# Adapter matrices A and B loaded ahead of the first packed words, a warm-up of 14 matmuls, and the first unpacking behind the value chain

## The chip, the cores and the metric

One NeuronCore of a Trainium2 chip runs the kernel. The metric is device time in microseconds (us). A profiled execution also has a span: the time from its first to its last instruction. The engines are called PE (TensorE, with PEld for its weight loads), DVE (VectorE), ACT (ScalarE), POOL (GpSimd) and SP (SyncE, which here only issues DMAs).

## What is computed

`x` has 8 batches of 256 tokens of 1024 features, in f32. Each batch names an adapter. The result is `x` plus a quantised layer applied to that adapter's output:

```python
Bx  = jnp.einsum('bni,bri->bnr', x, B[ids])        # rank 16
out = jnp.einsum('bnr,bor->bno', Bx, A[ids])
idx = interleave(weight_packed >> 4, weight_packed & 15)
W   = centroids[idx] * repeat(scales, 64)          # 1024 x 1024
y   = x + jnp.einsum('bsk,ok->bso', out, W)
```

## The kernel before

The kernel never forms `out`. It decodes W in 16 steps of 128 x 512 weights, multiplies each by the gathered A (`asel`) into a small matrix M (eight batches times 16 ranks are 128 rows), and multiplies M with `Bx`.

**The start.** SP and ACT issue the loads, each on a queue of its own. `load_words` (L171) loads the packed words of some steps to the four groups of 32 partitions, one DMA for a group: SP issues groups 0 and 1, ACT groups 2 and 3. Piece 0 is steps 0 and 1 (64 KB for a group), piece 1 steps 2 to 7 (192 KB), piece 2 the rest (256 KB). SP's order (L191 to L200) is the centroids, words of piece 0, two copies of the scales, A, words of piece 1, four chunks of x, words of piece 2, four chunks of x. ACT's order (L238 to L243) is the constants, the ids, words of piece 0, the third copy of the scales, B, words of piece 1.

POOL zeroes a tile (L281), adds up small constants, and splits the scales into three bf16 parts (L291 to L301). PE runs 11 matmuls of 128 x 512 zeros as a warm-up (L498), waits for `sel`, the one-hot selection of adapters (L502), then gathers A and B: for each of the two, eight chunks of 128 x 128 f32 times `sel` (L503 to L508). An f32 matmul shows as two instructions, so this gather is 16 instructions for A and 16 for B. ACT copies the two results from PSUM to `asel` and `bsel` (L253, L256).

DVE makes the 16 values from the centroids in a chain of small operations (L361 to L402), each waiting for the one before through the helper `stage` (L313). From L391 on, `stage` takes `code_of`: then one quarter of the first pair's codes is unpacked from the words (L323) between the operation and the wait. POOL makes the lookup table from `chosen` (L304). After `value` (L401), DVE compares the codes of steps 0 and 1 with the values (L405, L406).

**The steps.** Each step's codes are matched to the four values of a partition group. DVE makes three of the four matches (L336, 0.81 us each), and ACT makes the fourth in two passes (`dist` L219, `match` L223); in steps 0, 4, 8 and 12 (`ALONE`) DVE makes all four. ACT waits for the codes (`s_code`), and for `bsel` to be copied, before its first `dist`, that of step 1. PE looks up the weights (L441), spreads the scales (L469), and projects with `asel` (L455); ACT copies the spread scales from PSUM (L230); DVE multiplies weights and scales (L347). In between, PE makes `Bx` in steps 1 to 6 (L477) and the results `y` from step 8 on (L492), to which DVE adds x (L354).

The order is written out by hand: each engine runs its own list, and waits on semaphores. The change touches only the issue order of SP and ACT, the length of the warm-up, and the place of the first four unpackings in DVE's list. DVE runs its list in order, so what is behind a waiting instruction waits as well.

Of the kernel before, what the change touches and what calls it, by code (L numbers as in the profile page):

```python
# [5 lines left out]
P = 128  # L6
# [11 lines left out]
GROUPS = 4  # L18
CPG = CODES // GROUPS
# [23 lines left out]

Y_AT = {8: (0,), 9: (1,), 10: (2,), 11: (3,), 13: (4,), 14: (5,)}

WARM_UP = 11


XP = 3
# [33 lines left out]
def build(nc, xT, ids, A, Bn, packed, cent, scales, consts, pattern, scratch, outT):  # L83
    ctx = ExitStack()
    with ctx:  # L85
# [85 lines left out]
        def load_words(queue, piece, groups):  # L171

            u0, u1 = PIECES[piece]
            for g in groups:
                queue.dma_start(words[g * KK:(g + 1) * KK, u0:u1, :], packed[:, u0:u1, :]).then_inc(s_pk[piece], 16)
# [10 lines left out]
        @block.sync  # L186
        def _(sp):
            def load_x(c):
                sp.dma_start(x_sb[:, c, :], xT[c * P:(c + 1) * P, :]).then_inc(s_x[c], 16)

            sp.dma_start(cent_sb[:, :], cent).then_inc(s_cent, 16)  # L191
            load_words(sp, 0, (0, 1))
            load_scales(sp, (0, 1))
            sp.dma_start(an_sb[:, :], A).then_inc(s_a, 16)
            load_words(sp, 1, (0, 1))
            for c in range(4):
                load_x(c)
            load_words(sp, 2, (0, 1))
            for c in range(4, CH):
                load_x(c)  # L200
            y_out = outT.rearrange("(c q) t -> q c t", q=P)
            for i in range(2 * CH):
                c, n = i // 2, i % 2 * HALF
                sp.wait_ge(s_res, i + 1)
                sp.dma_start(y_out[:, c, n:n + HALF], x_sb[:, c, n:n + HALF]).then_inc(s_out, 16)
            sp.wait_ge(s_out, 16 * 2 * CH)

        @block.scalar
        def _(act):
            J = CPG - 1  # L210

            def compare(step):
                par, slot = step // 2 % 2, step % 2
                act.wait_ge(s_code, 4 * (step // 2) + 4)
                if step >= 2:
                    act.wait_ge(s_rec, step - 1)
                if fourth_by_scalar(step) > 1:
                    act.wait_ge(s_fourth, fourth_by_scalar(step) - 1)
                nc.scalar.activation(dist[:, :], code[:, par, slot].rearrange("p n q u o -> p (n q u o)"), ACT.Abs,  # L219
                                     bias=ncode[:, J:J + 1]).then_inc(s_dist, 1)  # L220
                copy_scales(step - 1)
                act.wait_ge(s_dist, fourth_by_scalar(step))
                nc.scalar.activation(match[:, slot, J].rearrange("p n q o -> p (n q o)"), dist[:, :], ACT.Relu,  # L223
                                     bias=value[:, J:J + 1], scale=nvalue[:, 0:1]).then_inc(s_fourth, 1)

            def copy_scales(step):
                act.wait_ge(s_sps, step + 1)
                if step >= 2:
                    act.wait_ge(s_w, step - 1)
                nc.scalar.activation(scale_sb[:, step % 2, :], ps[:, scale_bank(step), :], ACT.Copy).then_inc(s_scp, 1)  # L230

            def copy_m(qt):
                act.wait_ge(s_m, ST * (qt + 1))
                if qt >= 2:
                    act.wait_ge(s_y, 4 * (qt - 1))
                nc.scalar.activation(m_sb[:, qt % 2, :], ps[:, M_BANK, 0:OQ], ACT.Copy).then_inc(s_mc, 1)  # L236

            act.dma_start(con[:, :], consts).then_inc(s_con, 16)  # L238
            act.dma_start(ids_sb[:, :], ids.partition_broadcast(P)).then_inc(s_ids, 16)
            load_words(act, 0, (2, 3))  # L240
            load_scales(act, (2,))
            act.dma_start(bn_sb[:, :], Bn).then_inc(s_b, 16)
            load_words(act, 1, (2, 3))  # L243
            act.wait_ge(s_con, 16)
            nc.scalar.activation(ncode[:, :], con[:, C_CODE:C_CODE + CPG], ACT.Copy, scale=-1.0).then_inc(s_ncode, 1)  # L245
            act.wait_ge(s_ncode, 1)
            act.wait_ge(s_own, 1)
            for q in range(2):
                nc.scalar.activation(pick_row[:, :, q, :], con[:, C_RANK:C_RANK + STEPS].unsqueeze(2)
                                     .broadcast_to([P, STEPS, P // 2]), ACT.Copy, scale=own[:, q:q + 1]).then_inc(s_pick, 1)  # L250

            act.wait_ge(s_ag, 1)
            nc.scalar.activation(asel[:, :, :].rearrange("p c n -> p (c n)"),  # L253
                                 ps[:, Y_BANK:Y_BANK + 2, :].rearrange("p b n -> p (b n)"), ACT.Copy).then_inc(s_asel, 1)
            act.wait_ge(s_bg, 1)
            nc.scalar.activation(bsel[:, :, :].rearrange("p c n -> p (c n)"),  # L256
                                 ps[:, Y_BANK + 2:Y_BANK + 4, :].rearrange("p b n -> p (b n)"), ACT.Copy).then_inc(s_bsel, 1)
            act.wait_ge(s_value, 1)
            nc.scalar.activation(nvalue[:, :], value[:, J:J + 1], ACT.Copy, scale=-1.0).then_inc(s_nvalue, 1)
            act.wait_ge(s_nvalue, 1)  # L260
            for step in range(STEPS):
                if step == 2:
                    load_words(act, 2, (2, 3))
                if step not in ALONE:
                    compare(step)
                elif step:
                    copy_scales(step - 1)
                if step == max(BX_AT) + 1:
                    act.wait_ge(s_own, 1)
                    act.wait_ge(s_bx, 1)  # L270
                    for b in range(BPG):
                        nc.scalar.activation(bxs[:, b * SEQ:(b + 1) * SEQ], ps[:, BX_BANK, b * SEQ:(b + 1) * SEQ],
                                             ACT.Copy, scale=own[:, b:b + 1]).then_inc(s_bxs, 1)
                if step % ST == 1 and step > ST:
                    copy_m(step // ST - 1)
            copy_scales(STEPS - 1)
            copy_m(QTS - 1)
# [32 lines left out]
        def _(dve):  # L310
            count = [0]

            def stage(*instructions, code_of=None):  # L313
                for ins in instructions:
                    count[0] += 1
                    ins.then_inc(s_dve, 1)
                if code_of:
                    unpack_one(0, *code_of)
                dve.wait_ge(s_dve, count[0])

            def unpack_one(pair, nib, u):
                src = words[:, pair * 2:pair * 2 + 2, :].rearrange("p u (q i) -> p u q i", q=2)
                return nc.vector.tensor_scalar(code[:, pair % 2, :, nib, :, u, :], src, 8 * u + 4 * (1 - nib), 15,  # L323
                                               ALU.logical_shift_right, ALU.bitwise_and).then_inc(s_code, 1)

            def unpack(pair):
                if pair in (1, 4):
                    dve.wait_ge(s_pk[1 if pair == 1 else 2], 16 * GROUPS)
                for nib in range(2):
                    for u in range(SUB):  # L330
                        unpack_one(pair, nib, u)
# [18 lines left out]
            def add_x(c, h):  # L350
# [36 lines left out]
            stage(nc.vector.scalar_tensor_tensor(exact[:, :, :], mants, 128.0, back[:, :, :], ALU.mult, ALU.is_equal))  # L387

            stage(nc.vector.scalar_tensor_tensor(liked[:, :, :], exact[:, :, :], float(NMU), pref, ALU.mult, ALU.add))
            dve.wait_ge(s_pk[0], 16 * GROUPS)  # L390
            stage(nc.vector.tensor_reduce(best[:, :], liked[:, :, :].rearrange("p t j -> p j t"), AX.X, ALU.max), code_of=(0, 0))  # L391
            stage(nc.vector.tensor_tensor(pick[:, :, :], liked[:, :, :],
                                          best[:, :].unsqueeze(1).broadcast_to([P, NMU, CPG]), ALU.is_equal), code_of=(0, 1))
            stage(nc.vector.tensor_tensor(picked[:, :, :, :], half[:, :, :, :],
                                          pick[:, :, :].unsqueeze(1).broadcast_to([P, PARTS + 1, NMU, CPG]), ALU.mult), code_of=(1, 0))
            nc.vector.tensor_reduce(chosen[:, :, :], picked[:, :, :, :].rearrange("p k t j -> p k j t"), AX.X,
                                    ALU.add).then_inc(s_chosen, 1)
            unpack_one(0, 1, 1)
            dve.wait_ge(s_chosen, 1)

            nc.vector.scalar_tensor_tensor(value[:, :], chosen[:, PARTS, :], 2.0 ** -8, power[:, :], ALU.mult,  # L401
                                           ALU.mult).then_inc(s_value, 1)  # L402
            dve.wait_ge(s_value, 1)
            dve.wait_ge(s_code, 4)
            compare(0)  # L405
# [169 lines left out]
```

## Time and profile before

| | us |
|---|---|
| median of the runs shown (two: 103.24 and 105.0) | 104.12 |
| profiled execution, device time | 103.45 |
| its span | 101.6 |
| PE busy | 81.9 (81%) |
| DVE busy | 84.0 (83%) |
| ACT busy | 63.6 (63%) |

The profiled execution's time lies 1.85 us above its span. Busy times are sums over the span; as several engines are busy at once and the kernel has stages with different limits, they say little about which engine sets the end of a stage. "PEclk" is the granted clock of TensorE: 1.00 is 2.4 GHz, 0.50 is 1.2 GHz.

### The profile page before, as it was taken

What the parts mean: (1) busy time and instruction counts of PE and PEld (TensorE: products, weight loads), DVE (VectorE), ACT (ScalarE), POOL (GpSimd) and SP (SyncE); (2) the same over time, 40 slices, a digit from 0 to 9 for tenths busy, and PEclk for the clock granted to TensorE, in tenths of its full rate; (3) what the DMA queues carried; (4) which work ended last, traced back from release to release, by engine and by line L of the source; (5) the groups of instructions that cost most, each with busy time, mean ns of one, the idle gap of its engine ahead of it and who ended that gap; (6) DMA issues with size and microseconds to landing.
All of it is one profiled execution on the core that took longest, in us unless ns stands there. A gap on an engine that the chain in (4) does not pass through costs nothing.

```text
span 101.6 us, 1881 instructions
## 1 busy us (share of the span) xinstructions
PE 81.9 (81%) x763; PEld 38.5 (38%) x763; DVE 84.0 (83%) x138; ACT 63.6 (63%) x53; POOL 5.8 (6%) x13
## 2 busy tenths in 40 slices
PE   6930499767889999999999999994899999998000
PEld 2300498223344453535455253532244534462000
DVE  0699999264889999497989999999999999862950
ACT  0292005999999798998489999809701899801000
POOL 1179300000000000000000000000000000000000
PEclk9998558999999999999999999999957999999975
DMA  1789999999999992000000037360555400973496
GB/s 55 212 302 313 265 374 419 416 351 229 242 252 348 413 406 110 0 6 0 0 0 0 10 123 290 132 281 0 218 192 237 185 0 0 385 302 145 166 408 252
DMA packets 4905, 20.42 MB, mean 201 GB/s; under 512 B 961, under 2 KB 1089, under 8 KB 3745
## 3 DMA queue, kind: packets, MB, share of 16 engines
q1 hardware_dynamic: 4128, 18.49, 50.0%
q10 hardware_dynamic: 768, 1.82, 6.2%
q8 instruction: 6, 0.10, 0.4%
q14 instruction: 3, 0.02, 0.1%
HBM read 11.92 MB, written 8.39 MB: 200 GB/s over the span
## 4 chain that ended last, share of the span: by engine, by line
PE 33%; DVE 28%; ACT 13%; issue 10%; DMA 8%; SPq 2%; DVEq 1%; ACTq 0%
DVE x_sb L354 11%; DVE match L336 11%; PE ps L441 10%; DMA an_sb<-A 8%; PE ps L477 7%; PE ps L455 6%; ACT match L223 6%; PE ps L506 6%; DVE code L323 4%; ACT dist L219 4%; DVE w_sb L347 3%; ACT scale_sb L230 3%; PE ps L492 3%; PE ps L469 2%; DVEq L85 1%
## 5 line engine op out<-in xcount | busy, mean ns | idle before, releaser
L336 DVE TENSOR_SCALAR match<-code,con,value 128x2048 bf16<-128x2048 uint16 x52 | 38.9, 809 | 0.0
L441 PE MATMUL ps<-match,table 128*32 128x512 bf16 x512 | 32.2, 393 | 0.2 <-ACT match L223 0.2
L219 ACT ACTIVATE dist<-code,ncode 128x2048 bf16<-128x2048 uint16 x12 | 24.0, 2002 | 5.1 <-PE ps L441 3.7
L223 ACT ACTIVATE match<-dist,value,nvalue 128x2048 bf16<-128x2048 bf16 x12 | 25.0, 2084 | 0.0
L441 PEld LDWEIGHTS ps<-match,table 128*32 128x32 f16 x512 | 13.5, 99 | 20.7 <-issue 5.2
L354 DVE TENSOR_TENSOR x_sb<-ps,x_sb 128x1024 f32<-128x1024 f32 x16 | 18.7, 1220 | 3.1 <-PE ps L492 3.1
L455 PE MATMUL ps<-w_sb,asel 128*128 128x256 f32 x64 | 18.1, 407 | 0.0
L347 DVE TENSOR_TENSOR w_sb<-ps,scale_sb 128x512 f32<-128x512 f32 x16 | 11.0, 689 | 7.5 <-ACT scale_sb L230 4.9
L455 PEld LDWEIGHTS ps<-w_sb,asel 128*128 128x128 f32 x64 | 11.0, 192 | 7.8 <-issue 6.8
L492 PE MATMUL ps<-bxs,m_sb 32*128 32x512 f32 x64 | 11.9, 633 | 2.3 <-DVE x_sb L354 1.8
L323 DVE TENSOR_SCALAR code<-words 128x1024 uint16<-128x1024 uint16 x32 | 11.9, 430 | 0.0
L230 ACT ACTIVATE scale_sb<-ps 128x512 f32<-128x512 f32 x16 | 9.3, 581 | 0.0
L469 PE MATMUL ps<-scale_parts,pick_row 96*128 96x512 bf16 x16 | 6.2, 385 | 3.2 <-ACT scale_sb L230 3.1
L506 PE MATMUL ps<-sel,an_sb 128*128 128x128 f32 x16 | 3.8, 429 | 5.7 <-DMA an_sb<-A 5.7
L477 PE MATMUL ps<-x_sb,bsel 128*32 128x512 f32 x64 | 8.1, 601 | 0.0
L236 ACT ACTIVATE m_sb<-ps 128x256 f32<-128x256 f32 x4 | 1.5, 381 | 9.1 <-PE ps L455 9.1
L492 PEld LDWEIGHTS ps<-bxs,m_sb 32*128 32x128 f32 x64 | 3.8, 183 | 7.2 <-issue 4.5
L506 PEld LDWEIGHTS ps<-sel,an_sb 128*128 128x128 f32 x16 | 3.5, 330 | 6.6 <-issue 6.6
L499 PE MATMUL ps<-zeros 128*128 128x512 bf16 x11 | 4.9, 632 | 1.0 <-POOL zeros L281 1.0
L253 ACT ACTIVATE asel<-ps 128x1024 f32<-128x1024 f32 x1 | 1.0, 1025 | 7.1 <-PE ps L506 7.1
L245 ACT ACT_TABLE_LOAD x1 | 1.3, 1283 | 4.5 <-issue 4.5
L469 PEld LDWEIGHTS ps<-scale_parts,pick_row 96*128 96x128 bf16 x16 | 1.6, 97 | 5.8 <-ACT scale_sb L230 5.1
(44 smaller groups left out, 26.0 us busy)
## 6 DMA issues: line engine op xcount, KB each, us to landing
x_sb<-xT SPq DMA_DIRECT2D x8, 1024.0 KB, 21.7
outT<-x_sb SPq DMA_DIRECT2D x16, 512.0 KB, 2.8
an_sb<-A SPq DMA_DIRECT2D x1, 512.0 KB, 8.4
bn_sb<-B ACTq DMA_DIRECT2D x1, 512.0 KB, 8.6
words<-packed SPq DMA_DIRECT2D x2, 256.0 KB, 19.1
words<-packed ACTq DMA_DIRECT2D x2, 256.0 KB, 11.0
words<-packed SPq DMA_DIRECT2D x2, 192.0 KB, 7.7
words<-packed ACTq DMA_DIRECT2D x2, 192.0 KB, 9.0
```

Of the source, the lines that this page charges most:

```text
L219: nc.scalar.activation(dist[:, :], code[:, par, slot].rearrange("p n q u o -> p (n q u o)"), ACT.Abs, bias=ncode[:, J:J + 1]).then_inc(s_d ...
L223: nc.scalar.activation(match[:, slot, J].rearrange("p n q o -> p (n q o)"), dist[:, :], ACT.Relu, bias=value[:, J:J + 1], scale=nvalue[:, ...
L230: nc.scalar.activation(scale_sb[:, step % 2, :], ps[:, scale_bank(step), :], ACT.Copy).then_inc(s_scp, 1)
L323: return nc.vector.tensor_scalar(code[:, pair % 2, :, nib, :, u, :], src, 8 * u + 4 * (1 - nib), 15, ALU.logical_shift_right, ALU.bitwise_ ...
L336: nc.vector.tensor_scalar(match[:, slot, j].rearrange("p n q o -> p (n q o)"), code[:, par, slot].rearrange("p n q u o -> p (n q u o)"), c ...
L347: nc.vector.tensor_tensor(w_sb[:, slot, :], ps[:, W_BANK[slot], :], scale_sb[:, slot, :], ALU.mult).then_inc(s_w, 1)
L354: nc.vector.tensor_tensor(dst, ps[:, bank:bank + 2, :].rearrange("p b n -> p (b n)"), dst, ALU.add).then_inc(s_res, 1)
L441: last = nc.tensor.matmul(ps[t * KK:(t + 1) * KK, W_BANK[slot], :], table[:, j, k, :], match[:, slot, j, nib, q, :], start=(j == 0 and k = ...
L455: last = nc.tensor.matmul(m, asel[:, s * SUB + u, :], w_sb[:, slot, u * OQ:(u + 1) * OQ], start=(s == 0 and u == 0), stop=(s == ST - 1 and ...
L477: last = nc.tensor.matmul(ps[g * GR:(g + 1) * GR, BX_BANK, :], bsel[:, c, g * GR:(g + 1) * GR], x_sb[:, c, g * TG:(g + 1) * TG], start=(c ...
L492: y = nc.tensor.matmul(ps[:, y_banks(c) + g, :], m_sb[rows, qt % 2, c % CPQ * P:(c % CPQ + 1) * P], bxs[rows, :], start=True, stop=True)
L506: last = nc.tensor.matmul(ps[:, bank + c // 4, (c % 4) * BR:(c % 4 + 1) * BR], natural[:, c * P:(c + 1) * P], sel[:, :], start=True, stop= ...
```

## The change

A and B move ahead of the words of piece 0 on SP's and ACT's queue, behind the scales. The warm-up has 14 matmuls in place of 11. The four unpackings of the first pair, until now between operations of the value chain, stand behind `value`, and the wait for their words with them.

```diff
-WARM_UP = 11
+WARM_UP = 14
...
             sp.dma_start(cent_sb[:, :], cent).then_inc(s_cent, 16)
-            load_words(sp, 0, (0, 1))
             load_scales(sp, (0, 1))
             sp.dma_start(an_sb[:, :], A).then_inc(s_a, 16)
+            load_words(sp, 0, (0, 1))
             load_words(sp, 1, (0, 1))
...
             act.dma_start(ids_sb[:, :], ids.partition_broadcast(P)).then_inc(s_ids, 16)
-            load_words(act, 0, (2, 3))
             load_scales(act, (2,))
             act.dma_start(bn_sb[:, :], Bn).then_inc(s_b, 16)
+            load_words(act, 0, (2, 3))
             load_words(act, 1, (2, 3))
...
-            def stage(*instructions, code_of=None):
+            def stage(*instructions):
                 for ins in instructions:
                     count[0] += 1
                     ins.then_inc(s_dve, 1)
-                if code_of:
-                    unpack_one(0, *code_of)
                 dve.wait_ge(s_dve, count[0])
...
-            dve.wait_ge(s_pk[0], 16 * GROUPS)
-            stage(nc.vector.tensor_reduce(best...), code_of=(0, 0))
-            stage(nc.vector.tensor_tensor(pick...), code_of=(0, 1))
-            stage(nc.vector.tensor_tensor(picked...), code_of=(1, 0))
+            stage(nc.vector.tensor_reduce(best...))
+            stage(nc.vector.tensor_tensor(pick...))
+            stage(nc.vector.tensor_tensor(picked...))
             nc.vector.tensor_reduce(chosen...).then_inc(s_chosen, 1)
-            unpack_one(0, 1, 1)
             dve.wait_ge(s_chosen, 1)
             nc.vector.scalar_tensor_tensor(value...).then_inc(s_value, 1)
+            dve.wait_ge(s_pk[0], 16 * GROUPS)
+            unpack(0)
             dve.wait_ge(s_value, 1)
             dve.wait_ge(s_code, 4)
             compare(0)
```

## Rows read from the trace of the kernel before

**Rows 1.** The chain that ended last, in order: start us, us, what

```profile
3.03 8.39 DMA an_sb<-A
...
11.56 5.94 PE ps L506 x32
...
18.67 2.00 ACT dist L219
...
30.77 1.00 PE ps L477 x8
```

**Rows 2.** Timeline of PE, 0 to 18 us: start, us, instruction, idle before

```profile
0.99 4.88 PE L499 MATMUL ps<-zeros 128*128 128x512 bf16 x11 [0.99 <-POOL zeros L281]
11.56 3.75 PE L506 MATMUL ps<-sel,an_sb 128*128 128x128 f32 x16 [5.69 <-DMA an_sb<-A]
15.11 2.38 PE L506 MATMUL ps<-sel,bn_sb 128*128 128x128 f32 x16
```

**Rows 3.** Windows: us, busy PE, PEld, DVE, ACT, POOL, then PEclk, DMA share, GB/s

```profile
8.00:10.00 2.00, 0.00 (x0) 0.00 (x0) 2.00 (x4) 0.23 (x1) 1.85 (x3) 0.79 1.06 299
10.00:12.00 2.00, 0.44 (x2) 0.47 (x3) 1.96 (x6) 0.00 (x0) 0.99 (x2) 0.50 1.06 270
...
14.00:16.00 2.00, 2.00 (x12) 2.00 (x11) 2.00 (x4) 0.65 (x1) 0.00 (x0) 0.50 0.98 406
16.00:18.00 2.00, 2.00 (x25) 1.63 (x28) 2.00 (x5) 0.85 (x2) 0.00 (x0) 1.00 1.06 442
```

**Rows 4.** Timeline of DVE, 16 to 28 us

```profile
17.05 1.42 DVE L323 TENSOR_SCALAR code<-words 128x1024 uint16<-128x1024 uint16 x4
21.26 0.69 DVE L347 TENSOR_TENSOR w_sb<-ps,scale_sb 128x512 f32<-128x512 f32 x1 [2.79 <-ACT scale_sb L230]
21.87 2.25 DVE L336 TENSOR_SCALAR match<-code,con,value 128x2048 bf16<-128x2048 uint16 x3
25.84 0.69 DVE L347 TENSOR_TENSOR w_sb<-ps,scale_sb 128x512 f32<-128x512 f32 x1 [1.72 <-ACT scale_sb L230]
```

**Rows 5.** Timeline of the DMA issues, 1 to 4 us: start, us, queue

```profile
1.18 0.88 SPq L175 DMA_DIRECT2D words<-packed  x2
...
2.10 0.89 SPq L180 DMA_DIRECT2D scale_f<-scales  x2
2.60 0.44 ACTq L180 DMA_DIRECT2D scale_f<-scales  x1
3.03 0.42 SPq L194 DMA_DIRECT2D an_sb<-A  x1
3.08 0.45 ACTq L242 DMA_DIRECT2D bn_sb<-B  x1
```

**Rows 6.** DMA issues, by narrow windows of the issue time: KB, us to landing

```profile
words<-packed SPq DMA_DIRECT2D x1, 192.0 KB, 6.7
...
x_sb<-xT SPq DMA_DIRECT2D x1, 1024.0 KB, 12.2
words<-packed SPq DMA_DIRECT2D x1, 192.0 KB, 8.8
words<-packed ACTq DMA_DIRECT2D x1, 192.0 KB, 10.3
...
x_sb<-xT SPq DMA_DIRECT2D x2, 1024.0 KB, 29.6
```

**Rows 7.** Timeline of DVE, 11 to 12 us

```profile
11.36 0.58 DVE L401 SCALAR_TENSOR_TENSOR value<-chosen,power 128x4 f32<-128x4 f32 x1
11.98 0.81 DVE L336 TENSOR_SCALAR match<-code,con,value 128x2048 bf16<-128x2048 uint16 x1
```

**Rows 8.** Timeline of POOL, 5 to 12 us

```profile
5.66 0.61 POOL L292 CAST scale_parts<-scale_f 96x512 bf16<-96x512 f32 x1 [1.74 <-DMA scale_f<-scales]
...
11.26 0.67 POOL L304 TENSOR_TENSOR table<-con,chosen 128x256 f16<-128x256 f32 x1 [0.94 <-DVE chosen L396]
```

**Rows 9.** The page, part 5: costliest groups, the line of x times B

```profile
L477 PE MATMUL ps<-x_sb,bsel 128*32 128x512 f32 x64 | 8.1, 601 | 0.0
```

More of the change, by code:

```diff
@@ L389, in _ @@
             stage(nc.vector.scalar_tensor_tensor(liked[:, :, :], exact[:, :, :], float(NMU), pref, ALU.mult, ALU.add))
-            dve.wait_ge(s_pk[0], 16 * GROUPS)
-            stage(nc.vector.tensor_reduce(best[:, :], liked[:, :, :].rearrange("p t j -> p j t"), AX.X, ALU.max), code_of=(0, 0))
+            stage(nc.vector.tensor_reduce(best[:, :], liked[:, :, :].rearrange("p t j -> p j t"), AX.X, ALU.max))
             stage(nc.vector.tensor_tensor(pick[:, :, :], liked[:, :, :],
-                                          best[:, :].unsqueeze(1).broadcast_to([P, NMU, CPG]), ALU.is_equal), code_of=(0, 1))
+                                          best[:, :].unsqueeze(1).broadcast_to([P, NMU, CPG]), ALU.is_equal))
             stage(nc.vector.tensor_tensor(picked[:, :, :, :], half[:, :, :, :],
-                                          pick[:, :, :].unsqueeze(1).broadcast_to([P, PARTS + 1, NMU, CPG]), ALU.mult), code_of=(1, 0))
+                                          pick[:, :, :].unsqueeze(1).broadcast_to([P, PARTS + 1, NMU, CPG]), ALU.mult))
             nc.vector.tensor_reduce(chosen[:, :, :], picked[:, :, :, :].rearrange("p k t j -> p k j t"), AX.X,
                                     ALU.add).then_inc(s_chosen, 1)
-            unpack_one(0, 1, 1)
             dve.wait_ge(s_chosen, 1)
```

## The prediction

> **What bounds the kernel now.** The page's busy times come first: PE, DVE and ACT are each busy for well over half of the span, so no single engine bounds the whole. The next view is the chain that ended last, in order of time, and of it the start, where the change lies. It begins with the load of A, issued at 3.03 us and landed 8.39 later, at 11.42 [rows 1]. Then PE gathers A and B in 32 matmuls, 5.94 us, to 17.50. ACT copies `bsel` and makes `nvalue`, and its first `dist` starts at 18.67, that is 1.17 after the gather. From there ACT's passes of steps 1 to 3 are the chain, and at 30.77 PE takes over with the products of x. So up to about 30 us every microsecond that the gather ends earlier reaches the end of the kernel, as long as nothing else is late by then.
>
> The timeline of PE shows what the gather waits for and at what speed it runs. The warm-up ends at 0.99 + 4.88 = 5.87, then PE is idle for 5.69 us until A is there [rows 2]. The windows show the granted clock: it falls inside 8 to 10 us (0.79 as a mean), is 0.50 up to 16, and 1.00 from 16 on [rows 3]. A's 16 matmuls take 15.11 - 11.56 = 3.55 us, all at the lower level (1.2 GHz), 0.222 each. B's start at 15.11; up to 16.0 four of them run at 0.222, and the other 12 take the 1.49 us to 17.49, 0.124 each, at the upper level (2.4 GHz). So the gather would take 32 x 0.124 = 3.97 us at the upper level throughout, and 32 x 0.222 = 7.1 at the lower.
>
> The third view is DVE's timeline behind the start. It unpacks the second pair at 17.05 to 18.47, waits 2.79 us for ACT's `scale_sb`, multiplies at 21.26, makes three matches, and waits again for 1.72 before 25.84 [rows 4]. That is the room which DVE has before it becomes the late one.
>
> **The loads.** On SP two DMAs of words (0.88 us of issue) stood ahead of the scales and A. Without them the scales are issued at 1.18 in place of 2.10, and A at 2.10 in place of 3.03: 0.93 earlier [rows 5]. On ACT the third scales and B move up by the same two places, by some 0.95. What A gains at its landing is bounded below by nothing: at 10 to 12 us the DMA engines are fully busy at 270 GB/s [rows 3], and if the slowest of them sets A's landing by all that it has to carry, the order changes little. Above it is bounded by the issue and the transfer together: 256 KB of words no longer lie ahead of A and B, which at 270 GB/s are 0.97, so 0.93 + 0.97 = 1.9. I take 0.95, the issue alone, because it moves everything that A's landing hangs on by one amount: A then lands at 10.47.
>
> By the Trainium skill, "DMA: Bandwidth & Descriptors", section "Queues, rings and completion order", loads of one queue need not complete in order, as each is split over several DMA engines and is done when the last of these is. The trace agrees: words issued at 3.50, behind A, took 6.7 us and landed at 10.2, ahead of A's 11.42 [rows 6]. By that rule A's place in the queue buys less than its issue time, and the gain here would be between 0 and 0.95.
>
> **The warm-up.** Its 11 matmuls took 4.88 us, 0.44 each, which is 512 columns at the 1.2 GHz level (the clock column says 1.00 there, but the spacing doesn't bear that out). Three more cost 3 x 0.44 = 1.3 us, or half of it if the clock has risen by then. So the warm-up ends at 6.5 to 7.2, well ahead of A at 10.47: it delays nothing. What it changes is the idle time before the gather, 5.69 us now and 10.5 - 7.2 = 3.3 to 10.5 - 6.5 = 4.0 then. Before, the clock fell during the idle time, between 8 and 10 us, and the gather's first 16.0 - 11.56 = 4.44 us ran at the lower level. With the shorter idle time the part of the gather at the lower level is somewhere between none and all of those 4.44 us. Between these lie 5.94 - 3.97 = 1.97 us of gather time, so the gain is 0 to 1.97; I take 1.0, the middle, for want of a row that is nearer to one end.
>
> **The unpacking.** Four unpackings in a row take 1.42 [rows 4]. They leave the chain that makes the values, so `value`, which starts at 11.36 now [rows 7], can only come earlier; POOL's splitting, which starts at 5.66 when the scales land [rows 8], moves forward too, and holds DVE's small operations up at other places. I take `value` done at 10.9, between 11.94 (no gain) and 10.5 (1.42 less). The table (0.67 on POOL) follows `chosen` as before, so it is not later than now.
>
> Behind `value` now stand the wait for the words of piece 0, the four unpackings, and then everything on DVE. These words land behind A and B. They can't land much after the words of piece 1, which stand behind them in both queues and landed at 12.8 (SP, 8.8 after issue) and 14.3 (ACT, 10.3) [rows 6]. As they are a quarter of A's and B's bytes, I take 0.8 after A, 11.3. Then the unpackings end at 12.75, and `compare(0)` starts at 12.8 in place of 11.98 [rows 7]: 0.8 later, with bounds of 12.4 (words there when `value` is done) and 14.3 + 1.5 = 15.8.
>
> This is hidden. DVE makes seven matches and the second pair's unpackings and would be ready for the first multiplication at 18.47 + 0.8 = 19.3; ACT's `scale_sb`, with the gain of 1.95, is ready at 21.26 - 1.95 = 19.3, which leaves DVE no wait there. The next wait, 1.72 before 25.84 [rows 4], is untouched, as it is behind ACT and ACT runs on. So DVE may be late by 2.79 + 1.72 = 4.5 us against now before the kernel is later than now, and by 2.5 before the gain of 1.95 is cut. If that cover is gone each microsecond costs one. ACT's first `dist` needs the codes (12.8) and `bsel` (1.17 after the gather, later than that), so it stays with the gather. The first look-up needs the four matches of step 0, at 12.8 + 4 x 0.74 = 15.8, about when the gather ends, and nothing on the chain waits for it until ACT has done its first `dist`.
>
> **The sum.** 103.45 (the profiled execution, 1.85 above its span) minus 0.95 for the landing and 1.0 for the clock is 101.5. The profiled execution lies 0.7% under the median of 104.12, and within the runs shown (103.24 to 105.0). Behind 30 us the whole moves forward: PE never waited for x [rows 9], and x's last two chunks, 29.6 us after an issue at about 10 [rows 6], are there at 40.7 and needed in step 6: four steps behind the product at 30.77 [rows 1], which belongs to step 2, at 4.58 us each (21.26 to 25.84 [rows 4]), so near 49.
>
> **Rivals.**
> 1. The clock stays at its upper level through the whole gather, since the idle time is now short. For it: the idle time shrinks by a third, and the clock fell only in the second half of the old one. Against it: it fell well ahead of 10 us, and A is expected behind that. The time is 103.45 - 0.95 - 1.97 = 100.5.
> 2. The clock is no better than before: it falls in the idle time and the gather runs 4.44 us at the lower level. For it: the warm-up ends well before A in any case. The time is 103.45 - 0.95 = 102.5. By the Trainium skill, "TensorE: Matmul & The Clock Gate", section "What's actually happening", the moment at which the clock rises differs between executions of one kernel by its place at the start. One trace can't show that; by it single executions of the changed kernel would fall on this case, the forecast and rival 1 alike.
> 3. A lands no earlier, as the DMA engines are full from 8 us on [rows 3] and its slowest engine carries as much as before. The gather starts at 11.5, idle time is 4.4 to 5.0, the clock falls. The time is 103.4.
> 4. Slower: the words of piece 0 come late and hold up all of DVE. Were they as late as the first chunk of x, which stands behind them and landed at 16.6 (issue at 4.44 and 12.2) [rows 6], the unpackings would end at 18.1 and `compare(0)` start 6.2 later than now. Of this 4.5 is covered, so the cost is 1.7 and the time 105.2. It decides from a `compare(0)` at 16.5 on. Against it: the words of piece 1, behind them as well, were there by 14.3.
>
> **How the numbers follow.** The forecast (gain 1.4 to 2.6, so 100.9 to 102.1) has 0.36, rival 1 0.25, rival 2 0.22, rival 3 0.11, rival 4 0.06. The range leaves out the tail of rival 1 in which A lands earlier by all of 1.9 as well (99.6) and most of rival 4: 100.0 to 103.5. Two per cent, about what a measurement of this kernel can tell from no change, is 2.08 us of the median, so the border is 102.0, or 101.4 if the profiled execution is the truer reference. Rival 1 and about two thirds of the forecast lie under it: 0.25 + 0.24 = 0.49. Slower by over 2% is a part of rival 4 and what was overlooked, 0.05; within 2% is the rest, 0.46.
>
> **What would show it.** Right: A lands at 10 to 10.9, the first gather matmul follows at once, the 32 end near 15.4 to 15.6, ACT's first `dist` starts near 16.7, the words of piece 0 are waited for after `value` for less than 1 us, and DVE's wait before its first multiplication is nearly gone while ACT's chain to 30 us has the same intervals. Wrong: a gather that starts at 11.5 or takes 5.9 us again; `compare(0)` after 14.5; or a gain at the first `dist` that is no longer there at 30 us, because DVE, PE or x became late in between.

## The result and the profile after

The changed kernel takes 100.17 us as the median of 11 runs (98.68 to 102.49), the kernel before 104.53 of 10 (103.24 to 105.1). The ratio is 0.952 (95% interval 0.945 to 0.959). The forecast was 101.5: a gain of 1.95 us, where the medians show 4.4. The profiled execution takes 99.41 with a span of 97.6, so 4.0 of span are gone. Between executions the kernel before spreads by 2%, so kernels that were measured at different times are compared by medians and profiles here. Ratios are taken over the executions in the faster of two states alone, so a ratio need not be the quotient of the medians beside it.

The chain that ended last shows where the 4.0 us went (start us, us, what; it answers to [rows 1]):

```profile
2.10 5.82 DMA an_sb<-A
...
8.06 5.45 PE ps L504 x32
...
14.68 2.00 ACT dist L219
...
26.78 0.99 PE ps L475 x8
```

A lands at 7.92 in place of 11.42: 3.5 us earlier, of which the issue explains 0.93. The gather takes 5.45 in place of 5.94, another 0.49. ACT's first `dist` starts 3.99 earlier, PE's second product of x (step 2) 3.99 earlier, and the span ends 4.0 earlier. From the first `dist` to the end the span is as long as before, 82.9 us.

The timeline of PE shows that the idle time shrank from 5.69 [rows 2] to 2.01 us, where 3.3 to 4.0 were reckoned: A came earlier than forecast. The warm-up too ended earlier, at 6.05 in place of 6.5 to 7.2. The windows answer to [rows 3]:

```profile
0.99 5.06 PE L497 MATMUL ps<-zeros 128*128 128x512 bf16 x14 [0.99 <-POOL zeros L281]
...
8.06 3.61 PE L504 MATMUL ps<-sel,an_sb 128*128 128x128 f32 x16 [2.01 <-DMA an_sb<-A]
...
11.46 2.03 PE L504 MATMUL ps<-sel,bn_sb 128*128 128x128 f32 x16
```

```profile
8.00:10.00 2.00, 1.94 (x10) 1.97 (x11) 1.91 (x3) 0.47 (x1) 1.47 (x2) 0.55 1.07 336
10.00:12.00 2.00, 2.00 (x13) 2.00 (x13) 1.97 (x6) 0.29 (x1) 0.87 (x1) 0.59 1.00 324
12.00:14.00 2.00, 2.00 (x26) 1.59 (x28) 1.89 (x4) 1.20 (x2) 0.00 (x0) 1.00 1.00 414
```

The clock still fell, now just as the gather began, and was low for all of A's 16 matmuls but the first. So here the shorter idle time did not keep the clock up.

DVE's timeline answers to [rows 4, 7]. The unpackings follow `value` without a wait for the words, `compare(0)` starts at 12.21 (11.98 before, 12.8 in the forecast), the first wait of 2.79 is gone, and of the second 0.37 is left:

```profile
10.17 0.16 DVE L397 SCALAR_TENSOR_TENSOR value<-chosen,power 128x4 f32<-128x4 f32 x1
10.25 1.86 DVE L321 TENSOR_SCALAR code<-words 128x1024 uint16<-128x1024 uint16 x4
12.21 5.15 DVE L334 TENSOR_SCALAR match<-code,con,value 128x2048 bf16<-128x2048 uint16 x7
...
18.62 0.68 DVE L345 TENSOR_TENSOR w_sb<-ps,scale_sb 128x512 f32<-128x512 f32 x1
...
21.85 0.69 DVE L345 TENSOR_TENSOR w_sb<-ps,scale_sb 128x512 f32<-128x512 f32 x1 [0.37 <-ACT scale_sb L230]
```

The DMA engines differ most from 4 to 6 us. The same window, first of the kernel before and then of the changed one (the last three columns are the clock, the DMA share and GB/s):

```profile
4.00:6.00 2.00, 1.87 (x5) 0.41 (x3) 1.83 (x11) 1.48 (x2) 0.34 (x1) 1.00 0.70 202
```

```profile
4.00:6.00 2.00, 2.00 (x8) 0.65 (x6) 1.79 (x11) 1.24 (x1) 0.85 (x2) 1.00 1.04 406
```

Before, they moved half as much in that time (202 GB/s against 406), at a busy share of 70% against 104%.

### The profile page after: what moved, and what is told of

Its sections match the earlier page's. It is cut to its first block, busy times and chain, and to the rows that moved or that the text cites. A ratio compares the mean times of both kernels' runs of the same rounds, so it can differ in the third digit from the quotient of the medians.

```text
span 97.6 us, 1886 instructions
## 1 busy us (share of the span) xinstructions
PE 81.9 (84%) x766; PEld 37.9 (39%) x766; DVE 83.8 (86%) x138; ACT 63.5 (65%) x53; POOL 5.9 (6%) x13
## 3 DMA queue, kind: packets, MB, share of 16 engines
HBM read 11.92 MB, written 8.39 MB: 208 GB/s over the span
## 4 chain that ended last, share of the span: by engine, by line
PE 34%; DVE 29%; ACT 14%; issue 10%; DMA 6%; SPq 1%; DVEq 1%; ACTq 0%
DVE x_sb L352 11%; DVE match L334 11%; PE ps L439 11%; PE ps L475 7%; PE ps L453 6%; ACT match L223 6%; DMA an_sb<-A 6%; PE ps L504 6%; DVE code L321 4%; ACT dist L219 4%; DVE w_sb L345 3%; ACT scale_sb L230 3%; PE ps L490 3%; PE ps L467 2%; DVEq L85 1%
## 5 line engine op out<-in xcount | busy, mean ns | idle before, releaser
L439 PE MATMUL ps<-match,table 128*32 128x512 bf16 x512 | 32.7, 395 | 0.3 <-ACT match L223 0.2
L439 PEld LDWEIGHTS ps<-match,table 128*32 128x32 f16 x512 | 13.2, 99 | 21.7 <-issue 5.6
L497 PEld LDWEIGHTS ps<-zeros 128*128 128x128 bf16 x14 | 1.7, 131 | 3.8 <-issue 2.5
```

What stands on the lines that cost most here:

```text
L439: last = nc.tensor.matmul(ps[t * KK:(t + 1) * KK, W_BANK[slot], :], table[:, j, k, :], match[:, slot, j, nib, q, :], start=(j == 0 and k = ...
```

## The experiments

**Which of the three edits it is.** Each edit was made alone, and the warm-up was taken back in the changed kernel.

```diff
 # order_only: the kernel before, with
-            load_words(sp, 0, (0, 1))
             load_scales(sp, (0, 1))
             sp.dma_start(an_sb[:, :], A)
+            load_words(sp, 0, (0, 1))
 # and the same for ACT's queue
```

> The kernel before with the new load order alone (11 warm-up matmuls, unpackings still inside the value chain). Theory, the order makes the gain: A lands near 7.9 us as in the changed kernel, the gather starts at once, and nearly the whole gain is there; the chain now waits for the words (landing 9.4 to 9.9), which puts compare(0) near 13.2 and costs 0.3 to 0.6 of it: ratio 0.955 to 0.965. Rival, the unpacking or the warm-up makes it: A lands at 10.5 to 11.4 and the ratio is 0.98 to 1.00.

```diff
 # unpack_only: the kernel before, with
-    unpack_one(0, *code_of)     # inside stage
+    unpack(0)                   # behind value, with its wait for the words
```

> The kernel before with the first four unpackings behind value alone (old load order, 11 warm-up matmuls). Theory, the order makes the gain: A still lands near 11.4, the first dist near 18.7, ratio 0.995 to 1.005, with DVE's wait before its first multiplication changed by less than 1 us. Rival, the value chain sets the start of the steps: ratio 0.98 or less.

```diff
 # warm_only: the kernel before, with
-WARM_UP = 11
+WARM_UP = 14
```

> The kernel before with 14 warm-up matmuls alone. Theory, the order makes the gain: A lands near 11.4, the clock still falls in the idle time of over 4 us, gather 5.5 to 6 us, ratio 0.995 to 1.00. Rival, the clock makes the gain: the gather takes 4 us and the ratio is 0.98.

```diff
 # after_warm11: the changed kernel, with
-WARM_UP = 14
+WARM_UP = 11
```

> The changed kernel with 11 warm-up matmuls again. Theory, the order makes the gain and the warm-up next to nothing: A lands near 7.9, the gather takes 5.4 to 6 us, ratio 0.95 to 0.957. Rival, the warm-up is worth what the forecast took (1.0 us): the gather takes 6.5 to 7.1 us and the ratio is 0.962 to 0.97.

The kernel before, measured beside these four, had a median of 103.88. The order alone gave 100.19 (ratio 0.974, 0.965 to 0.983). By its median that is as good as the whole change's 100.17. The ratio is weaker than the whole change's 0.952, and its interval does not clear a gain of 2%, so the profile has to decide: order_only's span is 97.8 against 97.6, A lands at 8.1 and the first `dist` starts at 14.89, against 7.9 and 14.68. The unpacking alone gave 104.36 (1.016, 1.004 to 1.027) and the warm-up alone 104.28 (1.015, 1.000 to 1.031): no gain, if anything a loss. The changed kernel with 11 warm-up matmuls gave 100.97 (0.972, 0.940 to 1.003), within the spread of the changed kernel. The gathers of the order alone, then of the unpacking alone, in PE's timeline:

```profile
8.27 2.64 PE L506 MATMUL ps<-sel,an_sb 128*128 128x128 f32 x16 [2.39 <-DMA an_sb<-A]
...
10.70 3.00 PE L506 MATMUL ps<-sel,bn_sb 128*128 128x128 f32 x16
```

```profile
12.72 3.75 PE L504 MATMUL ps<-sel,an_sb 128*128 128x128 f32 x16 [7.88 <-DMA an_sb<-A]
16.26 2.46 PE L504 MATMUL ps<-sel,bn_sb 128*128 128x128 f32 x16
```

With the new order and 11 matmuls the gather lasts from 8.27 to 13.70, 5.43 us; after_warm11's lasts from 9.13 to 14.55, 5.42. With 14 it took 5.45. So no gain of the three added matmuls is seen, and the 0.49 us of the gather belong to the order too. In order_only the chain's wait for the words moved `compare(0)` only to 12.40, not to 13.2.

**Why A lands so early.** The kernels below change what stands ahead of A on its queue, when it is issued, and what follows it.

```diff
 # sp_only: the changed kernel, ACT's queue as before
-            load_scales(act, (2,)); B; load_words(act, 0, (2, 3))
+            load_words(act, 0, (2, 3)); load_scales(act, (2,)); B
 # act_only: the mirror, SP's queue as before
 # new_order_held: the changed kernel, with
+            sp.wait_ge(s_con, 16)       # ahead of A
+            act.wait_ge(s_con, 16)      # ahead of B
 # old_order_apart: the kernel before, group g of piece 0 with
-    packed[:, u0:u1, :]
+    packed[:, 2 * g:2 * g + 2, :]
 # old_order_alone: the kernel before, with
+            sp.wait_ge(s_a, 16)         # behind the issue of A
+            act.wait_ge(s_a, 16)        # behind the issue of B
 # thin_ahead, one_ahead: the changed kernel, half of piece 0's words back ahead of the scales
+            load_words(sp, 0, (0, 1), (0, 1))    # thin_ahead: step 0 of both groups
+            load_words(sp, 0, (0,))              # one_ahead: one of SP's two groups
```

> The changed kernel with ACT's queue in the old order (words, scales, B), SP's in the new one. Question: why A's load took 8.4 to 9.6 us from its issue in the old order and 5.8 to 6.9 in the new one, where only its issue (0.93 us) was reckoned with. Theory 1, words just ahead on the same queue slow A's own transfer: A takes 5.8 to 7 us here and B, behind words on ACT, 8 or more. Theory 2, what counts is the bytes ahead on both queues together: A takes 7 to 8 and B about the same.

> The mirror: SP's queue in the old order, ACT's in the new one. Theory 1: A takes 8.4 to 9.6 us again, and the first dist is as late as before (18.5 to 20). Theory 2: A takes 7 to 8.

> The changed kernel, but A and B are issued only when the constants have landed, near 3.3 us, with no words ahead of them. Theory 1: what is ahead counts, not the clock time of the issue, so A takes 5.8 to 7 us from its issue and lands at 9.1 to 10.3. Theory 3, a later issue runs into something that slows the DMA engines from 4 to 7 us whatever is ahead: A takes 8 us or more and lands after 11.3.

> The kernel before, but the four partition groups load the words of piece 0 from four different places of the packed words (steps 0 and 1, 2 and 3, 4 and 5, 6 and 7), so that no two DMAs of that piece read the same bytes; for groups 1 to 3 steps 0 and 1 are thus computed from other words. Theory 1a, four reads of the same 64 KB hold up the DMA engines: A takes 5.8 to 7 us from its issue and lands by 10. Theory 1b, it is their number and place in the queue: A takes 8.4 to 9.6 again.

> The kernel before, with everything behind A and B on both queues (words of piece 1, x) held back until A has landed. Question: are A and B slow in the old order by what is ahead of them or by what follows them? Theory, what is ahead: A takes 8 us or more from its issue again. Rival, what follows takes the DMA engines from the engine that is last with A: A takes 5 to 6.5 us. In both cases the whole is later than the kernel before by some us, since x and the words start late, so only A's landing counts.

> The changed kernel, but the words of step 0 (half of piece 0, again two DMAs on each queue, of 32 KB each) stand ahead of the scales as in the old order, and those of step 1 behind A and B. So as many DMAs lie ahead of A as in the old order, with half the bytes of words. If the number of loads ahead counts: A takes 8.3 to 9.6 us from its issue near 3.03. If their bytes count: A takes 7 to 7.7.

> The changed kernel, but one DMA of words (64 KB) on each queue stands ahead of the scales, the other behind A and B: half the number and half the bytes. If each load ahead costs A by its own: A takes 7 to 7.7 us from its issue near 2.57, landing at 9.6 to 10.3. If two loads are needed to hold it up (or none costs more than its issue): A takes 5.8 to 6.6, landing at 8.4 to 9.2.

The rows of the DMA issues (KB, us from issue to landing) of sp_only, act_only and new_order_held:

```profile
an_sb<-A SPq DMA_DIRECT2D x1, 512.0 KB, 4.6
bn_sb<-B ACTq DMA_DIRECT2D x1, 512.0 KB, 7.3
```

```profile
an_sb<-A SPq DMA_DIRECT2D x1, 512.0 KB, 8.7
```

```profile
an_sb<-A SPq DMA_DIRECT2D x1, 512.0 KB, 5.2
```

With the issue times of the timelines, all kernels side by side. A load of scales has the size and shape of a words load of piece 0, 64 KB to 32 partitions:

| | ahead of A on SP, besides the centroids | A issued at | took | landed at |
|---|---|---|---|---|
| before | 2 words, 2 scales | 3.03 | 8.4 | 11.4 |
| unpack_only, warm_only | the same | 3.02, 3.03 | 9.6, 9.2 | 12.6, 12.2 |
| old_order_apart | the same, other bytes for each group | 3.03 | 8.3 | 11.3 |
| act_only | the same (ACT: scales only) | 3.03 | 8.7 | 11.7 |
| old_order_alone | the same, nothing behind A | 3.03 | 7.3 | 10.3 |
| thin_ahead | 2 words of half size, 2 scales | 3.03 | 6.6 | 9.6 |
| one_ahead | 1 load of words, 2 scales | 2.57 | 5.2 | 7.8 |
| changed, order_only | 2 scales | 2.10 | 5.8, 6.0 | 7.9, 8.1 |
| after_warm11, after_warm20 | 2 scales | 2.10 | 6.9, 6.6 | 9.0, 8.7 |
| after_timed, warm20_timed | 2 scales | 2.10 | 6.4, 5.9 | 8.5, 8.0 |
| new_order_held | 2 scales, and a wait | 3.41 | 5.2 | 8.6 |
| sp_only, sp_only_timed | 2 scales (ACT: words and scales) | 2.10 | 4.6, 5.3 | 6.7, 7.4 |
| ab_first | nothing | 1.17 | 5.6 | 6.7 |

The held kernel shows how little the time of the issue counts: issued 1.31 us later than in the changed kernel, and later than in the kernel before, A still lands at 8.6, within the 7.9 to 9.0 of the new order. So the time of the issue is worth 0.7 us of these 1.31 at most, and the order itself about 2.8 (8.6 against 11.4). sp_only and act_only show that it is the order on A's own queue. B does as A does: 7.3 and 7.8 behind words on ACT, 6.1 without. Reading the same bytes four times is not the reason (8.3 with bytes apart).

Two things change together on that queue. The words leave the place ahead of A; and since they now stand behind it, the first load of x (1 MB) is issued 2.1 to 2.8 us after A, where it was 1.4 in the old order (1.7 in act_only). Only old_order_alone parts the two: with nothing behind it A took 7.3, 1.0 to 2.3 less than in the others of the old order. As far as one execution can show it, that much is due to what follows, and the rest, 0.4 to 2.1 us above the 5.2 to 6.9 of the changed and the held kernel, to what stands ahead.

It is above all the end of A that is late. Its load counts the semaphore up once for each of 16 parts, and the traces keep the time of each. Counted from the issue, half of the parts were in after 4.5 to 6.9 us in the kernels with SP's old order, and after 4.3 to 5.2 in those with two loads of scales ahead; the last came after 7.3 to 9.6 and after 4.6 to 6.9. In act_only fifteen parts had landed by 9.3 us, and the last landed at 11.7. In old_order_alone, where A landed at 10.3, the DMA engines had little left to do meanwhile (the last two columns are the DMA share and GB/s):

```profile
8.00:10.00 2.00, 0.00 (x0) 0.00 (x0) 2.00 (x6) 0.00 (x0) 1.87 (x3) 0.80 0.17 70
```

By an estimate, a share of 0.17 is what fewer than 3 of the 16 engines would give. That fits a few engines that are behind while the others are done; the traces do not keep which engine carried which part.

The number of loads or bytes ahead gives no simple price. Four full loads ahead (two of words, two of scales) went with 8.3 to 9.6, three (one_ahead) with 5.2, two with 4.6 to 6.9, none (ab_first) with 5.6; four with the two of words at half size (thin_ahead) with 6.6. Neither thin_ahead nor one_ahead fell where a price for each load or each byte would have put it, and both also have x issued later behind A (2.4 and 2.1 us); each is one execution. Of the other expectations on A, new_order_held came in under its 5.8 to 7 us, and old_order_alone between its two. Why parts of A come late behind four full loads, and not behind three, stays open.

**What is left behind the landing.**

```diff
 # after_warm20, warm20_timed: the changed kernel, with
-WARM_UP = 14
+WARM_UP = 20
 # ab_first: the changed kernel, with A and B ahead of the scales too
 # sp_only_timed: sp_only again; after_timed: the changed kernel again
```

> The changed kernel with 20 warm-up matmuls. Theory, the low clock in the gather is what is left of the idle time: with the warm-up lasting to 7 or 8 us the clock is 1.00 through the gather, which takes 4.0 us in place of 5.45, the first dist starts near 13.3, and DVE becomes the late one (its first multiplication stays near 18.6): gain over the changed kernel 0.3 to 1.0 us. Rival, the clock falls all the same: no gain.

> The changed kernel with A and B ahead of the scales as well. Theory, each small load ahead on the queue costs A more than its issue: A lands at 5.8 to 6.8 us and the gather starts at the end of the warm-up. But the scales land late, POOL splits late, the table follows the splitting, and the first look-up starts at 12.5 or later: the time is within 0.7 us of the changed kernel. Rival, only the issue counts: A lands at 7.0 and the gain over the changed kernel is 0.9 us.

> SP's queue in the new order, ACT's in the old one, timed. A lands near 6.7 and B near 10.4 as in the look before. Theory, the first dist (13.7 to 14.7) no longer sets the end, as DVE's first multiplication at 18.6 does: the time is the changed kernel's within 0.5 us. Rival, the first dist still sets it: 1.0 us faster than the changed kernel.

> The changed kernel again, beside the one with 20 warm-up matmuls on the same chip. A lands at 7.9 to 9 us, the gather's clock is low for a part, ratio 0.95 to 0.965.

> The changed kernel with 20 warm-up matmuls. Theory: the gather takes 4.0 us whatever the landing, so the time varies less and is 0.3 to 1.0 us under the changed kernel's. Rival: DVE, whose first multiplication is at 18.1 to 18.6 in both, sets the start of the steps: the times agree within 0.3 us.

With 20 matmuls the clock is 1.00 in all windows of the gather, and the gather of warm20_timed takes 3.81 us (8.11 to 11.92). So does that of one_ahead above, with 14. PE's timelines of the two:

```profile
0.99 6.82 PE L497 MATMUL ps<-zeros 128*128 128x512 bf16 x20 [0.99 <-POOL zeros L281]
8.11 2.02 PE L504 MATMUL ps<-sel,an_sb 128*128 128x128 f32 x16 [0.30 <-DMA an_sb<-A]
9.97 1.95 PE L504 MATMUL ps<-sel,bn_sb 128*128 128x128 f32 x16
```

```profile
7.90 2.02 PE L506 MATMUL ps<-sel,an_sb 128*128 128x128 f32 x16 [1.81 <-DMA an_sb<-A]
9.76 1.95 PE L506 MATMUL ps<-sel,bn_sb 128*128 128x128 f32 x16
```

With 14 matmuls the clock thus stayed up after 1.81 us of idle time in one_ahead, and for A's half (2.02) after 2.01 us in sp_only_timed; in the changed kernel it fell after the same 2.01 us. Which it will be is not settled by the idle time alone.

In warm20_timed A landed at 8.0, as early as in the first profile of the changed kernel (7.9). ACT's first `dist` starts at 13.10, against 14.68 there. But the second starts at 19.14 against 19.26: of 1.6 us, 0.1 is left. The reason is in ACT's and DVE's timelines of warm20_timed:

```profile
13.10 2.00 ACT L219 ACTIVATE dist<-code,ncode 128x2048 bf16<-128x2048 uint16 x1
16.45 0.60 ACT L230 ACTIVATE scale_sb<-ps 128x512 f32<-128x512 f32 x1 [1.34 <-PE ps L467]
...
19.14 2.00 ACT L219 ACTIVATE dist<-code,ncode 128x2048 bf16<-128x2048 uint16 x1
```

```profile
18.84 0.68 DVE L345 TENSOR_TENSOR w_sb<-ps,scale_sb 128x512 f32<-128x512 f32 x1
...
21.73 0.69 DVE L345 TENSOR_TENSOR w_sb<-ps,scale_sb 128x512 f32<-128x512 f32 x1
```

ACT now waits 1.34 us for the spread scales, which PE makes behind the first look-up, which waits for DVE's matches; and DVE no longer waits for ACT at either multiplication. The medians are 99.28 (98.46 to 100.36; ratio 0.951, 0.945 to 0.957) against 100.1 (98.41 to 101.16) for the changed kernel; the earlier after_warm20 had 99.04 (98.6 to 99.57). 20 matmuls seem 0.8 us better, but the ranges overlap, so that gain is not shown. sp_only_timed has 99.96 (99.42 to 100.63; ratio 0.970, 0.950 to 0.990): A at 7.4 and a first `dist` at 14.14, and the time of the changed kernel, as DVE's first multiplication is at 19.05.

ab_first went the other way: 103.46 (102.08 to 104.42), ratio 0.997 (0.988 to 1.006). The gain is gone, and not where it was expected. DVE's timeline, and PE's gather:

```profile
7.10 0.20 DVE L374 TENSOR_TENSOR half<-rem,con 128x44 f16<-128x44 f32 x1 [2.83 <-DMA ids_sb<-ids]
...
11.41 3.58 DVE L321 TENSOR_SCALAR code<-words 128x1024 uint16<-128x1024 uint16 x4 [1.20 <-DMA words<-packed]
15.10 5.26 DVE L334 TENSOR_SCALAR match<-code,con,value 128x2048 bf16<-128x2048 uint16 x7
...
21.63 0.67 DVE L345 TENSOR_TENSOR w_sb<-ps,scale_sb 128x512 f32<-128x512 f32 x1
```

```profile
8.46 3.65 PE L504 MATMUL ps<-sel,an_sb 128*128 128x128 f32 x16 [2.31 <-DVE sel L380]
```

A landed at 6.7, but the 4 KB of ids, issued at the same time on the other queue, took 5.8 us; DVE waited 2.83 for them, `sel` came late, and the gather waited for `sel`. POOL's splitting then ran beside the unpackings (3.58 us, against 1.86 in the changed kernel), and the words had been waited for as well (1.20). `compare(0)` at 15.10 puts DVE's first multiplication at 21.63, as late as before [rows 4].

## Why the prediction was wrong, point by point

**What bounds the kernel: right.** Every microsecond of the gather reached the end: 3.99 at the first `dist`, 4.0 in the span.

**The landing of A: wrong, and this is the step that failed.** It was put down as "0.95, the issue alone", between 0 and 1.9. It measured 3.5. The upper bound was made from the issue and the bytes at the mean rate of the DMA engines. But A lands with the last of its 16 parts, and in the old order on its queue A took 8.3 to 9.6 us (7.3 with nothing behind it) where it took 4.6 to 6.9 in the new one. The runs give the size of the term and show that the order makes it; why some parts come so late stays open. A sign stood in a row that the prediction does not use: 202 GB/s from 4 to 6 us with the engines 70% busy, half of what the changed kernel moved then. A's own 8.39 [rows 1] was taken as given, when it was the thing to be explained: 512 KB at even the 270 GB/s of [rows 3] would be 1.9 us.

The median of 100.17 lies inside the stated range of 100.0 to 103.5, but by luck: that end of the range stood for a gather at the full clock (rival 1), which did not happen, and the early landing of A filled its place.

The Trainium skill, "DMA: Bandwidth & Descriptors", section "Queues, rings and completion order", says that loads of one queue need not complete in order. That holds here: in the kernel before, words issued behind A landed ahead of it [rows 6]. The forecast drew from it that A's place buys less than its issue time; the 3.5 us and the held kernel show the opposite.

**The warm-up and the clock: the term of 1.0 us measured 0.49, and not by the warm-up.** In the new order the gather takes 5.4 us with 11 matmuls and with 14; before it took 5.94, and 6.0 in unpack_only and warm_only, where A came later still. The upper level of the forecast is met where the clock stays up (3.81 in warm20_timed and one_ahead, reckoned 3.97).

The Trainium skill, "TensorE: Matmul & The Clock Gate", section "What's actually happening", has the moment of the clock's rise differ between executions. The traces agree: the same 14 warm-up matmuls took 5.06 us in the changed kernel, 4.51 in sp_only_timed and 6.08 in warm_only. The clock's fall moves too: in order_only the clock is 0.87 from 8 to 10 us and 0.50 from 10 to 12, in the changed kernel 0.55 and 0.59. But the gathers of these two take 5.43 and 5.45, and 5.44 in after_timed: at the prediction's 0.222 and 0.124 us, an estimated 15 of the 32 matmuls ran at the lower level in each, wherever they lay. So in the two profiles of the changed kernel neither rival 1 nor rival 2 was seen; rival 1's full clock came in one_ahead, where A landed at 7.8.

**The unpacking: hidden, as reckoned, and smaller.** `compare(0)` is 0.23 later, not 0.8. `value` was done at 10.33, ahead of the earliest 10.5 that was reckoned, and the words were there by then; the four unpackings took 1.86 in place of 1.42. DVE's room of 4.5 us was the right number: a gain of 4.0 and a delay of 0.23 leave 0.3, and 0.37 is the wait that is left. So the kernel had just the room for what it gained; a further 1.6 us in the gather (warm20_timed) mostly stopped there.

**The rivals.** The forecast and rivals 1 to 3 all took A to land at 10.4 or later (the bound of 1.9 would have been 9.5), so none of them holds. Rival 4, words that hold up DVE, did not happen in the change. A part of its mechanism did in ab_first, where DVE waited 1.20 us for the words: `compare(0)` at 15.10 is under the 16.5 from which it was to be slower than before, and the time came out level with before.

## What to carry to other kernels

When a load takes much longer than its bytes need, find out what it waits for before an edit around it is priced: the issue time is then no bound for what a new place in the queue brings. Put the load that opens the chain ahead of the small loads that are needed later, but not so early that it meets the tiny ones that open another chain (ab_first). And reckon the room of the next engine (here DVE's 4.5 us of waits): it says how much of a further gain will arrive.

## What the runs showed of the hardware that was not expected

- A 512 KB load behind four loads of 64 KB to 32 partitions each on its queue took 8.3 to 9.6 us, and 7.3 with nothing behind it; behind three such loads it took 5.2 (one execution), behind two 4.6 to 6.9. It is the last few of its 16 parts that come late. The cause was not found.
- A load of 4 KB took 5.8 us where a 512 KB load was issued at the same time on the other queue (ab_first), against 2.7 in the kernel before.
- At a DMA share of 1.06 the engines moved 270 GB/s [rows 3], at 1.04 they moved 406 (4 to 6 us in the changed kernel), and at 0.70 in the kernel before 202: the DMA share alone does not tell how much is moved.
